# The first four units of a graph-network kernel worked together by slices of k

## The diff under test

x comes in five slices of k (sizes 1, 1, 2, 2, 2 of eight), and between the first three come the same k of all four first units. The other half of each unit follows. TensorE works the slices for all four units in four banks at once, then ends the units one by one. VectorE makes all these low parts, GpSimd none; two small loads are issued after the first split, and 24 warm-up matmuls take the place of 32.

```diff
-XC = 4
-WARM_UP = 32
+X_PARTS = ((0, 1), (1, 2), (2, 4), (4, 6), (6, 8))
+W_PARTS = ((0, 1), (1, 2), (2, 4))
+WARM_UP = 24
...
+        WHOLE = W_PARTS[-1][1]
+
+        def ring_part(tile, c):
+
+            k0, k1 = W_PARTS[c]
+            return tile[:, :].rearrange("p (u n) -> p u n", u=RING)[:, :, k0 * P:k1 * P]
+
+        def ring_rest(tile, u):
+
+            return tile[:, u * UNIT + WHOLE * P:(u + 1) * UNIT]
+
+        def x_part(tile, c):
+
+            return tile[:, X_PARTS[c][0] * N:X_PARTS[c][1] * N]
...
         def _(sp):
...
+            for c in range(len(X_PARTS)):
+                sp.dma_start(x_part(xt_raw, c), x_part(x_t, c)).then_inc(x_loaded[c], 16)
+                if c < len(W_PARTS):
+                    k0, k1 = W_PARTS[c]
+                    sp.dma_start(ring_part(raw, c),
+                                 weights[0:RING, :, k0 * P:k1 * P].rearrange("u p n -> p u n")).then_inc(part_loaded[c], 16)
+            for j in range(RING):
+                sp.dma_start(ring_rest(raw, j), weights[j][:, WHOLE * P:UNIT]).then_inc(raw_loaded[j], 16)
...
         def _(pool):
...
-            pool.wait_ge(lo_split, FIRST_LO)
-            for j in range(FIRST_LO, RING):
-                split_lo(j, j)
...
         def _(act):
...
+            for c in range(len(X_PARTS)):
                 act.wait_ge(x_loaded[c], 16)
+                a.activation(x_part(xt_hi, c), x_part(xt_raw, c), ACT.Copy).then_inc(x_hi, 1)
+                if c < len(W_PARTS):
+                    act.wait_ge(part_loaded[c], 16)
+                    a.activation(ring_part(w_hi, c), ring_part(raw, c), ACT.Copy).then_inc(part_hi, 1)
                 if c == 0:
+                    act.dma_start(tw[:, :], type_w.partition_broadcast(P)).then_inc(small_loaded, 16)
+                    act.dma_start(bias_col[:, :], bias_f).then_inc(small_loaded, 16)
+            for j in range(RING):
+                act.wait_ge(raw_loaded[j], 16)
+                a.activation(ring_rest(w_hi, j), ring_rest(raw, j), ACT.Copy).then_inc(hi_split, 1)
...
         def _(v):
...
+            for c in range(len(X_PARTS)):
                 v.wait_ge(x_hi, c + 1)
+                d.tensor_tensor(x_part(xt_lo, c), x_part(xt_raw, c), x_part(xt_hi, c), ALU.subtract).then_inc(x_ready, 1)
+                if c < len(W_PARTS):
+                    v.wait_ge(part_hi, c + 1)
+                    d.tensor_tensor(ring_part(w_lo, c), ring_part(raw, c), ring_part(w_hi, c),
+                                    ALU.subtract).then_inc(part_lo, 1)
+                if c == len(W_PARTS) - 1:
...
+            for u in range(RING):
+                v.wait_ge(hi_split, u + 1)
+                d.tensor_tensor(ring_rest(w_lo, u), ring_rest(raw, u), ring_rest(w_hi, u),
+                                ALU.subtract).then_inc(lo_split, 1)
...
         def _(pe):
...
+            pe.wait_ge(f_lo, RING)
+            for c, (k0, k1) in enumerate(W_PARTS):
+                for n, (w, x) in enumerate(((w_hi, xt_hi), (w_hi, xt_lo), (w_lo, xt_hi))):
+                    if n == 0:
+                        pe.wait_ge(x_hi, c + 1)
+                        pe.wait_ge(part_hi, c + 1)
+                    elif n == 1:
+                        pe.wait_ge(x_ready, c + 1)
+                    else:
+                        pe.wait_ge(part_lo, c + 1)
+                    for u in range(RING):
+                        for k in range(k0, k1):
+                            first_mm(u, w, x, k, start=n == 0 and k == 0)
...
+            for u in range(RING):
                 for n, (w, x) in enumerate(((w_hi, xt_hi), (w_hi, xt_lo), (w_lo, xt_hi))):
                     if n == 0:
                         pe.wait_ge(hi_split, u + 1)
+                        pe.wait_ge(x_hi, len(X_PARTS))
+                    elif n == 1:
+                        pe.wait_ge(x_ready, len(X_PARTS))
+                    else:
                         pe.wait_ge(lo_split, u + 1)
...
+                    for k in range(WHOLE, KT):
+                        last = first_mm(u, w, x, k, stop=n == 2 and k == KT - 1)
                 last.then_inc(unit_done, 1)
```

More of the change, by code:

```diff
@@ L228, in build @@
         unit_done = sem("unit_done")
-        x_loaded = [sem(f"x_loaded{c}") for c in range(XC)]
+        x_loaded = [sem(f"x_loaded{c}") for c in range(len(X_PARTS))]
+        part_loaded = [sem(f"part_loaded{c}") for c in range(len(W_PARTS))]
+        part_hi = sem("part_hi")
+        part_lo = sem("part_lo")
         edges_loaded = sem("edges_loaded")
@@ L311, in build @@
         stored = sem("stored")
-        FIRST_LO = 2
+        WHOLE = W_PARTS[-1][1]
[6 more added lines that the diff above has]
+            return tile[:, X_PARTS[c][0] * N:X_PARTS[c][1] * N]
         key_row = nc.dram_tensor("key_row", (1, E), F32, kind="Internal").ap()
@@ L607, in _ @@
             act.dma_start(erow_i[:, :], edges).then_inc(edges_loaded, 16)
[L608 to L612, removed]
+            for c in range(len(X_PARTS)):
                 act.wait_ge(x_loaded[c], 16)
-                a.activation(xt_hi[:, s], xt_raw[:, s], ACT.Copy).then_inc(x_hi, 1)
+                a.activation(x_part(xt_hi, c), x_part(xt_raw, c), ACT.Copy).then_inc(x_hi, 1)
+                if c < len(W_PARTS):
+                    act.wait_ge(part_loaded[c], 16)
+                    a.activation(ring_part(w_hi, c), ring_part(raw, c), ACT.Copy).then_inc(part_hi, 1)
                 if c == 0:
-                    split_unit(0)
-            for u in range(1, RING):
-                split_unit(u)
+                    act.dma_start(tw[:, :], type_w.partition_broadcast(P)).then_inc(small_loaded, 16)
[3 more added lines that the diff above has]
+                a.activation(ring_rest(w_hi, j), ring_rest(raw, j), ACT.Copy).then_inc(hi_split, 1)
             act.wait_ge(tw_dve, 1)
@@ L876, in _ @@
             d.scalar_tensor_tensor(key_f, pair_f, float(RELS), rel_row, ALU.mult, ALU.add).then_inc(rows_made, 1)
-            for c in range(XC):
-                s = slice(c * ACTS // XC, (c + 1) * ACTS // XC)
+            for c in range(len(X_PARTS)):
                 v.wait_ge(x_hi, c + 1)
[L880 to L896, removed]
+                d.tensor_tensor(x_part(xt_lo, c), x_part(xt_raw, c), x_part(xt_hi, c), ALU.subtract).then_inc(x_ready, 1)
@@ new lines, in _ @@
+                if c < len(W_PARTS):
[3 more added lines that the diff above has]
+                if c == len(W_PARTS) - 1:
+                    after(d.scalar_tensor_tensor(erow_a[:, :], src_row, float(PLACES), dst_row, ALU.mult, ALU.add))
+                    after(d.scalar_tensor_tensor(erow_a[:, :], erow_h[:, :], float(N - P * PLACES), erow_a[:, :],
+                                                 ALU.mult, ALU.add))
+                    d.scalar_tensor_tensor(place_f, rel_row, float(PAIRS), erow_a[:, :],
+                                           ALU.mult, ALU.add).then_inc(rows_made, 1)
+                    after(d.tensor_scalar(erow_k[:, 0:P], kind_row, 3, None, ALU.add))
+                    after(d.tensor_scalar(erow_k[:, P:2 * P], erow_k[:, 0:P], 3, None, ALU.bitwise_and))
+                    d.tensor_copy(kind_f, erow_k[:, P:2 * P]).then_inc(rows_made, 1)
+                    v.wait_ge(small_loaded, 32)
+                    after(d.tensor_scalar(tw3[:, :], tw[:, :], -1.0, None, ALU.mult))
+                    d.tensor_tensor(tw2[:, :], tw[:, :], tw3[:, :], ALU.min).then_inc(tw_dve, 1)
@@ L1218, in _ @@
                     mm(bank[7][:, 0:N], zeros[:, 0:P], zeros[:, 0:N], start=True, stop=True)
[L1220 to L1260, removed]
@@ L1262, in _, with first_mm @@
-            for u in (1, 2):
-                pe.wait_ge(f_lo, u + 1)
+            def first_mm(u, w, x, k, start=False, stop=False):
+                return mm(bank[u][:, 0:N], w[:, u * UNIT + k * P:u * UNIT + (k + 1) * P], x[:, k * N:(k + 1) * N],
+                          start=start, stop=stop)
+            pe.wait_ge(f_lo, RING)
[11 more added lines that the diff above has]
+                            first_mm(u, w, x, k, start=n == 0 and k == 0)
@@ L1264, in _ @@
+            pe.wait_ge(rows_made, 3)
+            pe.wait_ge(const_made, 6)
+            for n in range(4):
+                nc.tensor.transpose(bank[7][:, n * EC:(n + 1) * EC], erow_f[:, n * P:(n + 1) * P],
+                                    ident[0:EC, 0:EC]).then_inc(cols_turned, 1)
+            for u in range(RING):
                 for n, (w, x) in enumerate(((w_hi, xt_hi), (w_hi, xt_lo), (w_lo, xt_hi))):
@@ L1266, in _ @@
                         pe.wait_ge(hi_split, u + 1)
-                    if n == 2:
+                        pe.wait_ge(x_hi, len(X_PARTS))
+                    elif n == 1:
+                        pe.wait_ge(x_ready, len(X_PARTS))
+                    else:
                         pe.wait_ge(lo_split, u + 1)
[L1269 to L1273, removed]
+                    for k in range(WHOLE, KT):
```

(3 more changed lines are left out.)

## The program it belongs to

```python
q = x @ wq.T + bq
k = x @ wk.T + bk
v = x @ wv.T + bv
q2 = (q @ wiq.T + biq).reshape(N, H, D).transpose(1, 0, 2)
k2 = (k @ wik.T + bik).reshape(N, H, D).transpose(1, 0, 2)
v2 = (v @ wiv.T + biv).reshape(N, H, D).transpose(1, 0, 2)
mask = _build_mask(edge_index, edge_type, edge_type_weights, x.dtype)
scores = jnp.einsum('hnd,hmd->hnm', q2, k2) * scale + mask[None]
attn = jax.nn.softmax(scores, axis=-1)
```

## The kernel as it stood

| what | value |
| --- | --- |
| time, median of 3 runs | 760.39 us (760.3 to 760.7) |
| the profiled execution | 761.67 us, span 759.9 us |
| TensorE matmul busy | 744.8 us (98%) |
| VectorE, ScalarE, GpSimd busy | 379.8, 296.1, 405.5 us |
| ScalarE's first split of x begins | 5.73 us |
| ScalarE's split of unit 0 begins | 7.80 us |
| load of unit 4 asked for | 10.20 us |
| DMA share, mean of 16 engines, 10 to 50 us | 0.97 to 1.04 |

### Its profile

How to read it: one execution, slowest core, us unless ns; L and a number is a source line. 1 busy time by engine, 2 the same in 40 slices (tenths; PEclk the granted TensorE clock), 3 DMA queues, 4 the chain that set the end, 5 groups by cost and what they waited for, 6 DMA issues and landing times.

```text
span 759.9 us, 10592 instructions
## 1 busy us (share of the span) xinstructions
PE 744.8 (98%) x3757; PEld 647.0 (85%) x3757; DVE 379.8 (50%) x800; ACT 296.1 (39%) x465; POOL 405.5 (53%) x267
## 2 busy tenths in 40 slices
PE   9999999999999999999999999999999999999994
PEld 6999999998777788787888888888888888888883
DVE  5699995446369937651232414232232414232975
ACT  6463434334459833642322322322322322324312
POOL 4147788874678843454445445445445445445941
PEclk9999999999999999999999999999999999999997
DMA  8975555456311256733332332332332332325302
GB/s 328 401 294 138 139 131 147 115 134 199 58 1 1 47 177 192 306 125 100 111 107 88 110 107 86 110 106 88 110 103 90 111 102 91 111 83 165 113 28 84
DMA packets 34327, 97.58 MB, mean 128 GB/s; under 512 B 12086, under 2 KB 12087, under 8 KB 33782
## 3 DMA queue, kind: packets, MB, share of 16 engines
q1 hardware_dynamic: 24336, 92.42, 35.4%
q0 software_dynamic: 9616, 4.61, 4.7%
q10 hardware_dynamic: 342, 0.13, 0.1%
HBM read 89.59 MB, written 7.55 MB: 128 GB/s over the span
## 4 chain that ended last, share of the span: by engine, by line
PE 66%; POOL 12%; DMA 11%; issue 6%; DVE 3%; ACT 1%; POOLq 0%; SPq 0%; ACTq 0%; DVEq 0%
PE bank L1200 18%; PE bank L1201 18%; PE bank L1202 18%; DMA count_table<-found,place_at 6%; POOL count_table L533 5%; PE bank L1473 5%; PE bank L1470 4%; POOL late_table L521 3%; POOL mask_table L509 3%; DMA raw<-weights 3%; DMA mask_table<-mask_value,place_at 2%; PE bank L1318 2%; PE bank L1304 1%; POOL w_lo L480 1%; PE bank L1437 1%
## 5 line engine op out<-in xcount | busy, mean ns | idle before, releaser
L480 POOL TENSOR_TENSOR w_lo<-raw,w_hi 128x1024 fp32r<-128x1024 f32 x86 | 213.7, 2488 | 215.1 <-ACT w_hi L627 182.2
L627 ACT ACTIVATE w_hi<-raw 128x1024 fp32r<-128x1024 f32 x104 | 110.0, 1058 | 205.0 <-PE bank L1202 196.3
L1202 PE MATMUL bank<-w_hi,mean_lo 128*128 128x512 f32 x378 | 148.4, 393 | 0.0
L1201 PE MATMUL bank<-w_lo,mean_hi 128*128 128x512 f32 x378 | 148.3, 392 | 0.0
L1200 PE MATMUL bank<-w_hi,mean_hi 128*128 128x512 f32 x378 | 147.1, 389 | 0.0
L1140 DVE TENSOR_TENSOR bank<-bank,rcount 128x384 f32<-128x384 f32 x64 | 36.3, 567 | 199.3 <-PE bank L1473 199.1
L533 POOL DMA_INDIRECT count_table<-found,place_at x51 | 85.9, 1684 | 46.5 <-DMA count_table<-found,place_at 38.5
L1202 PEld LDWEIGHTS bank<-w_hi,mean_lo 128*128 128x128 f32 x378 | 70.9, 188 | 14.9
L1200 PEld LDWEIGHTS bank<-w_hi,mean_hi 128*128 128x128 f32 x378 | 71.1, 188 | 13.4
L1201 PEld LDWEIGHTS bank<-w_lo,mean_hi 128*128 128x128 f32 x378 | 70.9, 188 | 13.6
L865 DVE TENSOR_TENSOR w_lo<-raw,w_hi 128x1024 fp32r<-128x1024 f32 x56 | 68.4, 1222 | 24.5 <-ACT w_hi L627 10.7
(11 more groups left out here) (215 smaller groups left out, 1400.6 us busy)
## 6 DMA issues: line engine op xcount, KB each, us to landing
raw<-weights SPq DMA_DIRECT2D x144, 512.0 KB, 3.4
count_table<-nothing SPq DMA_DIRECT2D x8, 576.0 KB, 10.4
a_hi<-count_table SPq DMA_DIRECT2D x1, 4608.0 KB, 14.7
keys_b<-key_row POOLq DMA_DIRECT2D x1, 1728.0 KB, 15.6
xt_raw<-x_t SPq DMA_DIRECT2D x4, 384.0 KB, 7.5
keys_a<-key_row POOLq DMA_DIRECT2D x1, 1536.0 KB, 8.6
x<-x_nat SPq DMA_DIRECT2D x1, 1536.0 KB, 6.5
out_dram<-result SPq DMA_DIRECT2D x6, 256.0 KB, 2.0
```

Source lines behind the costliest of these rows:

```text
L480: g.tensor_tensor(w_lo[:, s], raw[:, s], w_hi[:, s], ALU.subtract).then_inc(lo_split, 1)
L627: a.activation(w_hi[:, s], raw[:, s], ACT.Copy).then_inc(hi_split, 1)
L1201: mm(dst, l_hi, r_lo, start=False, stop=False)
L1202: return mm(dst, l_lo, r_hi, start=False, stop=stop)
```

## Timing with the edit

Run time went up by 0.65%.

The changed kernel takes 765.86 us (765.08 to 766.27) against 760.75 us (760.3 to 761.78) measured beside it: 5.1 us more, ratio 1.0065 with a 95% interval of 1.0054 to 1.0076. The forecast was 760.8, with a range to 763.0. The profiled execution has a span of 764.4 us, 4.5 us above the 759.9 us of before. The kernel before ran 29 more times beside the experiments: 24 runs took 760.0 to 763.2 us, four took 766.0 to 767.2 us at a granted clock of 0.991 to 0.993 where the 24 have 0.995 to 0.997, and one, left out of the ratios, took 3948 us. None of these was traced, so whether the four met the same wait as the changed kernel is open.

A forecast was written before the change was run, and what follows sets the result against it. The prediction took the kernel as data-bound at the start, with the end moving with unit 6's landing through GpSimd's chain, not the first matmul. It summed 760.4 + 0.4 = 760.8 us, range 758.6 to 763.0.

The forecast's parts named there:

- The first matmul near 6.5 us: TensorE's first real matmul, at 8.96 us before, starts at about 6.5 us, between the first splits of x and unit 0.
- Unit 4 possible about 2 us sooner: On TensorE, after waits between the slices, unit 4 can begin at 24.5 us in place of 26.60.
- The bytes are the same and the queues stay full; the small slices and the later requests cost I estimate 0.4 us.: In the DMA queues, small slices and later requests add 0.4 us to 760.4, giving 760.8.
- Unit 6 as the one that could be late: Unit 6, ready near 33.5 us against TensorE's arrival at 34.9, lets only 1.4 of the 2 us pass, less any lateness.
- GpSimd's chain, which scatters masks and counts and then scales the probabilities, sets the end: GpSimd's scattered stores, behind unit 6's split, end last; TensorE already waits 0.7 us there and would wait longer if earlier.
- The rival named in the prediction: Unit 6 lands some 2.5 us later, behind units 4, 5 and clears; the chain passes it on: 762.9; slower overall 0.26.

## Afterwards

### Why the prediction was wrong

The main cause of the 5.1 us: the load of unit 4 is asked for at 16.47 us in place of 10.20, meets the broadcast of the keys, and lands at 27.2 in place of 16.1, just behind the keys (26.9). TensorE, done with the first four units at 25.2, starts unit 4 at 29.72 instead of 26.60 (3.1 us), and runs its first 14 matmuls at the low clock (2.2 us more). Less the 0.7 us that it no longer waits for GpSimd's probabilities, that is 4.6 us, where the traced spans differ by 4.5. A run of the kernel before with only that request, and what stands behind it on its queue, delayed to 15.99 us took 766.87 us against 761.02: the whole loss, without any of the slices.

- *The first matmul near 6.5 us.* It came at 7.82. The first slices of weights and x had their high parts by 6.44, but the 24 warm-up matmuls, 6.85 us of them, still stood in TensorE's queue. Their price was not in the sum.
- *Unit 4 possible about 2 us sooner.* About right: unit 4 was possible at 25.2, 1.4 us ahead of before, and with most of the keys' bytes left out unit 4 began at 24.27 against 26.73.
- *"The bytes are the same and the queues stay full; the small slices and the later requests cost I estimate 0.4 us."* This is the step that failed. The term of 0.4 us had to cover the late requests; on TensorE they cost 3.1 us of waiting and 2.2 us of slow matmuls. The bytes are the same, but their order is not. Between 16 and 28 us the keys moved 2.70 MB and the queue of weights and clears 1.63 MB, and the 512 KB of unit 4 took 10.7 us. With the keys asked for only after unit 4 had landed, the load took 4.1 us. Nor did the queues stay full: from 10 to 15 us the DMA share was 0.88 (321 GB/s) where before it was 1.03 (417). From 15 to 25 us the share was 0.98 to 0.99 against 1.03 to 1.04, and they moved 339 and 344 GB/s in the two halves where before it was 428 and 377.
- *Unit 6 as the one that could be late.* It was looked at because its 12.92 us load stood on the chain before. Unit 4 had been safe only through its early request, which the change takes away. Unit 6 was split 1.3 us later, at 32.45 in place of 31.16, and TensorE did not wait for it.
- *The clock.* It was not in the sum. The granted clock was 0.74 from 25 to 30 us and 0.57 from 30 to 35; before it stood at 1.00 in both. Matmuls 0.32 us apart (384 columns at 1.2 GHz), then 0.173 at a granted clock of 1.00, are the two levels, 1.2 and 2.4 GHz. The Trainium skill, "TensorE: Matmul & The Clock Gate", Part 1, names these as the two states of the clock, the lower for an idle array and the higher for a busy one; the trace agrees, with the fall behind a wait of 4.4 us.
- *GpSimd's chain, which scatters masks and counts and then scales the probabilities, sets the end.* Half right. It did come later, behind the later unit 6: its first scattered store at 41.76 us in place of 39.31, its scaling of the sixth pair of probabilities at 222.93 in place of 221.62. So by this chain alone the kernel would be some 1.3 us slower (an estimate from these two starts), not 0.4. But in the changed kernel TensorE no longer waited for GpSimd at the probabilities, so TensorE's own delay set the end. The limit is there all the same: with 26 matmuls of zeros in the 4.4 us wait, the clock held, TensorE came to the probabilities 1.7 us ahead of the changed kernel, waited 2.8 us for GpSimd, and the kernel took 768.77 us. With the keys asked for just behind unit 4's request, TensorE was 3 us ahead of the changed kernel, waited 3.3 us, and it took 768.21.

The rival named in the prediction, unit 6 landing 2.5 us late for 762.9 us, had the right kind of cause, a late landing, but the wrong unit and the wrong path, and lacked the clock.

### What to carry to other kernels

When several units of a ring are worked together, their buffers come free together and late: draw up when the *next* loads will be asked for, and what is in the queues at that moment, before counting what the earlier start gives. A load that was never waited for may be safe only because it was asked for ahead of a crowd; look at the loads that today wait for nothing as well as at those on the chain. And where a second path ends within a microsecond of the first, a gain on one is only kept if the other moves too.

### What the runs showed of the hardware

- Two queues at work together did not share by the bytes asked of them. The loads and clears asked for from 16.47 to 20 us came to 4.5 MB (four of 512 KB, four of 576 KB), the keys to 3.3 MB. From 16 to 28 us the keys' queue had 236 packets and 62.6% of the engines' time, the weights' queue 419 packets and 36.0%: 2.70 MB / 236 = 11.4 KB per packet against 1.63 MB / 419 = 3.9 KB. The Trainium skill, "DMA: Bandwidth & Descriptors", Queues, rings and completion order, says that an engine takes the queues that have work in turn, a packet at a time; that the queue with the larger packets got the larger share fits this, but the counts, 236 and 419, were not equal.
- The clock fell behind shorter waits too: 3.7 us ahead of unit 4 in the kernel before with unit 4's request delayed (granted 0.66 from 30 to 35 us), and 2.5 us ahead of unit 5 in the changed kernel with the keys asked for just behind unit 4's request (0.67 in the same stretch). Behind the 0.8 us that was left of the wait with 26 matmuls of zeros in it, it stayed at 1.00.
- With every edge sent to a spare place, so that each scattered store goes to the same 128 neighbouring words of 4 bytes, the count stores landed in 9.0 to 9.3 us, against 3.1 to 3.3 for the usual scattered places. Whether the neighbourhood or the repetition costs this was not tried.
